# A gated scan over 512 tokens: pair products and 256 chained steps replaced by 16-token blocks with prefix products

## The reference, cut to the layer that is changed

The model is a chain of eight residual layers. The seventh, `L1_attn_b`, is a gated recurrence: each of 8 heads has a state of 16 numbers, and each token multiplies it by a 16x16 gate matrix and adds an input.

## Time and profile before

| what | value |
|---|---|
| time, median of 3 runs | 924.63 us (923.01 to 925.34) |
| profiled execution, span of the slowest core (core 0) | 924.2 us (cores: 916.8 to 924.2) |
| busy share of the span: PE, DVE, ACT, POOL | 57%, 77%, 46%, 26% |
| first projection of the gates starts | 626.43 us |
| walk over the pairs, first multiply to the projection of the states | 655.7 to 844.2 us |
| projection of the states (L1856), first and last start | 844.2 and 845.9 us |
| ACT activation of 128x1088 values (exponential, L1725), mean of one | 1112 ns |
| ACT copy of 128x264 products out of PSUM (L1753), mean of one | 392 ns |
| chain that ended last: share of DVE L1679, L1671 | 11%, 2% |

### The profile page before, as it was taken

How to read it: one execution, slowest core, us unless ns; L and a number is a source line. 1 busy time by engine, 2 the same in 40 slices (tenths; PEclk the granted TensorE clock), 3 DMA queues, 4 the chain that set the end, 5 groups by cost and what they waited for, 6 DMA issues and landing times.

```text
span 924.2 us, 16420 instructions; the slowest of 8 cores (916.8 to 924.2 us)
## 1 busy us (share of the span) xinstructions
PE 527.3 (57%) x5632; PEld 395.2 (43%) x5644; DVE 711.7 (77%) x2756; ACT 427.7 (46%) x1037; POOL 236.8 (26%) x263
## 2 busy tenths in 40 slices
PE   4899657767857677677599956015525222221521
PEld 2799335634733356247346744005524222221320
DVE  4986499779742986797646657866999999997786
ACT  2222445446511564465356629821544444331882
POOL 4563332053001520520100000002644445410000
PEclk9999687968955889799759976557655555555655
DMA  7430000000000000000000000000000000000000
GB/s 184 111 98 1 1 0 2 1 1 1 2 0 0 1 2 1 1 1 1 0 2 1 2 1 0 0 0 1 2 2 2 2 2 2 2 2 1 1 0 11
DMA packets 12602, 10.32 MB, mean 11 GB/s; under 512 B 6519, under 2 KB 11238, under 8 KB 12390
## 3 DMA queue, kind: packets, MB, share of 16 engines
q1 hardware_dynamic: 12518, 9.26, 3.7%
HBM read 9.00 MB, written 0.26 MB: 10 GB/s over the span
## 4 chain that ended last, share of the span: by engine, by line
DVE 24%; ACT 11%; PE 10%; issue 5%; POOL 1%; POOLq 0%; DVEq 0%; ACTq 0%
DVE arena L1679 11%; ACT arena L1473 6%; PE P L1335 3%; PE P L1321 3%; DVE arena L1671 2%; DVE arena L1649 2%; DVE arena L1637 2%; ACT arena L1744 1%; PE P L1311 1%; PE P L1313 1%; ACT L1473 1%; DVE arena L1429 1%; DVE arena L1594 1%; PE P L1813 1%; ACT arena L1479 1%
## 5 line engine op out<-in xcount | busy, mean ns | idle before, releaser
L1679 DVE SCALAR_TENSOR_TENSOR arena<-arena 128x33 f32<-128x33 f32 x512 | 128.5, 288 | 3.3
L1827 PE MATMUL P<-arena,masks 128*128 128x8 f32 x64 | 18.6, 365 | 118.1 <-issue 58.4
L1744 ACT ACTIVATE arena<-arena 32x256 f32<-32x256 f32 x128 | 52.8, 412 | 69.0 <-DVE arena L1649 67.8
L230 POOL TENSOR_TENSOR small<-small,minus_half 128x4 f32<-128x4 f32 x11 | 11.1, 1011 | 247.5 <-DVE small L941 239.3
L1429 DVE TENSOR_SCALAR_CACHE_REDUCE arena<-arena,route 1x512 f32<-1x512 f32 x90 | 66.0, 733 | 3.2
L1827 PEld LDWEIGHTS P<-arena,masks 128*128 128x128 f32 x64 | 15.8, 307 | 122.5 <-issue 59.3
L1473 ACT ACTIVATE arena<-arena,phase_bias 1x512 f32<-1x512 f32 x98 | 60.9, 706 | 11.3 <-DVE arena L1424 11.2
L473 PE MATMUL P<-arena 128*128 128x128 f32 (+1 forms) x448 | 53.5, 278 | 5.4 <-issue 3.6
L473 PEld LDWEIGHTS P<-arena 128*128 128x128 f32 x448 | 51.7, 192 | 7.5 <-issue 5.6
L1671 DVE STREAM_TRANSPOSE arena<-statesT 128x32 f32<-128x32 f32 x255 | 53.7, 211 | 0.0
L1594 POOL TENSOR_TENSOR arena<-arena 128x512 f32<-128x512 f32 x28 | 41.7, 1511 | 31.4 <-DVE arena L1679 30.3
(11 more groups left out here) (333 smaller groups left out, 1712.0 us busy)
## 6 DMA issues: line engine op xcount, KB each, us to landing
wqkv<-in_L_ffn_wqkv SPq DMA_DIRECT2D x1, 1536.0 KB
gwa<-in_gates_a SPq DMA_DIRECT2D x1, 1088.0 KB, 5.8
turnt<-in_rope SPq DMA_DIRECT2D x2, 512.0 KB, 7.5
masks<-in_masks SPq DMA_DIRECT2D x1, 896.0 KB, 7.8
w<-in_L_ffn_w SPq DMA_DIRECT2D x1, 682.0 KB
wwo<-in_L_ffn_wo SPq DMA_DIRECT2D x1, 512.0 KB
fw<-in_routed_w SPq DMA_DIRECT2D x1, 320.0 KB
x<-in_x SPq DMA_DIRECT2D x1, 256.0 KB, 3.1
```

The source lines that it names most:

```text
L1679: eng.scalar_tensor_tensor(out=scan_junk[:, 2 * odd + at % 2], in0=row, scalar=1.0, in1=matrix[:, g % 2, k], op0=ALU.mult, op1=ALU.mult, a ...
L1744: ins = eng.activation(g_blocks[rows, chunk % 2, :, PAD * block:PAD * block + PAD], g_oddT[rows, CHUNK_PAIRS * c:CHUNK_PAIRS * c + CHUNK_P ...
L1827: eng.matmul(products(chunk)[:, :, PAD], eye, g_odd[:, g % 2, CHUNK_PAIRS * c:CHUNK_PAIRS * c + CHUNK_PAIRS, PAD], start=True, stop=True)
```

```diff
-CHUNK = 16
...
-        ARENA = 18688
+        ARENA = 30080
...
-        GROUP, CHUNK_PAIRS = 64, 8
...
+        GROUP, BLOCK, WIDE = 64, 16, 32
+        GROUPS, BLOCKS, TILE_BLOCKS, GROUP_BLOCKS = N // GROUP, N // BLOCK, T // BLOCK, GROUP // BLOCK
+        LATER = BLOCK - 1
+        RAISED_SLOTS, PADDED_SLOTS, TURNED_SLOTS, PRODUCT_BANKS = 4, 2, 5, 3
...
+        SCAN_ORDER = {
+            "tensor": "gates 0, gates 1, gates 2, product.1 0, product.2 0, product.3 0, product.4 0, product.5 0, gates 3, product.1 1, product.6 0, product.2 1, "
...
+                "product.13 3, product.14 3, product.15 3, mix 2, mix 3",
+            "scalar": "exp 0, exp 1, masked 0, masked 1, exp 2, exp 3, masked 2, kept.1 0, kept.2 0, kept.3 0, exp 4, kept.4 0, masked 3, kept.5 0, exp 5, masked "
...
+                "kept.9 3, kept.15 2, kept.10 3, kept.11 3, kept.12 3, kept.13 3, pick 2, kept.14 3, kept.15 3, pick 3",
+            "vector": "max 0, max 1, less 0, less 1, sum 0, sum 1, max 2, less 2, max 3, less 3, sum 2, turned 0, turned 1, sum 3, max 4, less 4, max 5, less 5, "
+                "sum 4, turned 2, turned 3, sum 5, max 6, max 7, turned 4, less 6, less 7, sum 6, sum 7, turned 5, turned 6, step 0, row 1, step 1, row 2, "
+                "step 2, row 3, step 3, row 4, step 4, row 5, step 5, row 6, step 6, row 7, step 7, row 8, select 0, turned 7, step 8, row 9, step 9, row 10, "
...
+                "0, add 1, step 24, row 25, step 25, row 26, step 26, row 27, step 27, row 28, step 28, row 29, step 29, row 30, step 30, row 31, states 2, "
+                "select 3, weigh 3, states 3, add 2, add 3",
+            "pool": "scaled 0, scaled 1, scaled 2, scaled 3, scaled 4, scaled 5, scaled 6, scaled 7, weigh 0, weigh 1, weigh 2",
+        }
...
+        product_bank = lambda n: P[:, 5 + n % PRODUCT_BANKS, :]
         class Scan(Stage):
...
+            def in_order(self, eng, base, order, steps_):
+                eng.wait_ge(slot_free, base + SLOTS)
+                done = self.waits(eng)
+                for step in order.split(", "):
+                    (name, _, place), j = step.split()[0].partition("."), int(step.split()[1])
+                    steps_[name](done, j, *([int(place)] if place else []))
+            def weigh(self, eng, done, j, ready):
+                done("start_chosen", j)
+                done("ends_kept", j)
+                if j == 0:
+                    done("cleared", 1)
+                eng.tensor_tensor(g_prefix[:, blocks_of(j)], g_prefix[:, blocks_of(j)], scan_start[:, blocks_of(j), :].unsqueeze(2).broadcast_to([128, TILE_BLOCKS, BLOCK, CELL]),
+                                  ALU.mult).then_inc(signals[ready], 1)
             def vector(self, eng, run, base):
+                def maximum(done, g):
+                    done("projected", g // 2)
+                    done("gates_less", g - RAISED_SLOTS)
+                    eng.tensor_reduce(g_max[:, g % RAISED_SLOTS], group_logits(g)[:, 0:CELL].rearrange("p c t -> p t c"), AX.X, ALU.max).then_inc(signals["max"], 1)
+                def less(done, g):
+                    slot = g % RAISED_SLOTS
+                    done("gates_input", g - RAISED_SLOTS)
+                    eng.tensor_scalar(gv_[:, slot], group_logits(g)[:, CELL], 1.0, None, ALU.mult)
+                    done("scaled", g - RAISED_SLOTS)
+                    done("max", g)
+                    eng.tensor_tensor(ge[:, slot], group_logits(g)[:, 0:CELL].rearrange("p c t -> p t c"), over(g_max[:, slot], GROUP, CELL), ALU.subtract)\
+                        .then_inc(signals["gates_less"], 1)
+                def total(done, g):
+                    slot = g % RAISED_SLOTS
+                    done("exp", g)
+                    eng.tensor_reduce(g_divisor[:, slot], ge[:, slot], AX.X, ALU.add).then_inc(signals["sum_kept"], 1)
+                    done("sum_kept", g)
+                    eng.reciprocal(g_divisor[:, slot], g_divisor[:, slot]).then_inc(signals["reciprocal"], 1)
+                def turned(done, g):
+                    done("gates_padded", g)
+                    if g >= TURNED_SLOTS:
+                        done("prefix_product", product_place[(g - TURNED_SLOTS) // 2, LATER])
+                    eng.transpose(g_turned[:, g % TURNED_SLOTS].rearrange("p b t c -> p (b t c)"), g_padded[:, g % PADDED_SLOTS].rearrange("p t c -> p (t c)"))\
+                        .then_inc(signals["gates_turned"], 1)
+                def row(done, b):
+                    done("block_ended", b - 1)
+                    if b == 1:
+                        done("cleared", 0)
+                    eng.transpose(scan_row[:, b, 0:WIDE], scan_carry[:, b - 1:b].broadcast_to([128, WIDE])).then_inc(signals["row_turned"], 1)
+                def step(done, b):
+                    done("ends_kept", b // TILE_BLOCKS)
+                    if b == 0:
+                        done("cleared", 0)
+                    done("row_turned", b - 1)
+                    eng.scalar_tensor_tensor(out=scan_junk[:, b % 2], in0=scan_row[:, b], scalar=1.0, in1=scan_end[:, b], op0=ALU.mult, op1=ALU.mult,
+                                             accum_out=scan_carry[:, b:b + 1]).then_inc(signals["block_ended"], 1)
+                def select(done, j):
+                    done("start_halved", j)
+                    eng.scalar_tensor_tensor(out=scan_start[:, blocks_of(j), 0:SCAN_M], in0=scan_row[:, blocks_of(j), SCAN_M:WIDE], scalar=parity[:, 1:2],
+                                             in1=scan_start[:, blocks_of(j), 0:SCAN_M], op0=ALU.mult, op1=ALU.add).then_inc(signals["start_chosen"], 1)
+                def weigh(done, j):
+                    self.weigh(eng, done, j, "weighed")
+                def states(done, j):
+                    if j < POOL_WEIGHED:
+                        done("weighed_pool", j)
                     else:
+                        done("weighed", j - POOL_WEIGHED)
+                    eng.tensor_reduce(statesT[:, T * j:T * j + T], g_prefix[:, blocks_of(j)].rearrange("p b t c -> p (b t) c"), AX.X, ALU.add).then_inc(signals["states"], 1)
+                def add(done, j):
+                    done("out", j)
+                    eng.tensor_tensor(x[:, j, :], x[:, j, :], P[:, j, T * j:T * j + T], ALU.add).then_inc(slot_free, 1)
+                self.in_order(eng, base, SCAN_ORDER["vector"], {
+                    "max": maximum, "less": less, "sum": total, "turned": turned, "row": row, "step": step, "select": select, "weigh": weigh, "states": states, "add": add})
             def scalar(self, eng, run, base):
+                def exponentials(done, g):
+                    done("gates_less", g)
+                    eng.activation(ge[:, g % RAISED_SLOTS], ge[:, g % RAISED_SLOTS], ACT.Exp).then_inc(signals["exp"], 1)
+                def masked(done, g):
+                    done("scaled", g)
+                    done("gates_turned", g - PADDED_SLOTS)
+                    later = g_prefix[:, group_blocks(g), 1:BLOCK, 0:SCAN_M]
                     for e in range(2):
+                        out_ = g_padded[:, g % PADDED_SLOTS, :, SCAN_M * e:SCAN_M * e + SCAN_M].rearrange("p (b t) c -> p b t c", b=GROUP_BLOCKS)
+                        ins = eng.activation(out_, later, ACT.Copy, scale=parity[:, e:e + 1])
+                    ins.then_inc(signals["gates_padded"], 1)
+                def kept(done, j, place):
+                    n = product_place[j, place]
+                    done("prefix_product", n)
+                    product = product_bank(n)[:, 0:TILE_BLOCKS * CELL].rearrange("p (b c) -> p b c", b=TILE_BLOCKS)
+                    eng.activation(g_prefix[:, blocks_of(j), place, :], product, ACT.Copy).then_inc(signals["prefix_kept"], 1)
+                    if place == LATER:
+                        done("prefix_kept", n)
+                        ends = g_prefix[:, blocks_of(j), LATER, :]
+                        for e in range(2):
+                            eng.activation(scan_end[:, blocks_of(j), SCAN_M * e:SCAN_M * e + SCAN_M], ends[:, :, 0:SCAN_M], ACT.Copy, scale=parity[:, e:e + 1])
+                        eng.activation(scan_end[:, blocks_of(j), WIDE], ends[:, :, SCAN_M], ACT.Copy).then_inc(signals["ends_kept"], 1)
+                def pick(done, j):
+                    done("row_turned", TILE_BLOCKS * j + TILE_BLOCKS - 2)
+                    eng.activation(scan_start[:, blocks_of(j), 0:SCAN_M], scan_row[:, blocks_of(j), 0:SCAN_M], ACT.Copy, scale=parity[:, 0:1]).then_inc(signals["start_halved"], 1)
+                self.in_order(eng, base, SCAN_ORDER["scalar"], {"exp": exponentials, "masked": masked, "kept": kept, "pick": pick})
             def pool(self, eng, run, base):
+                def scaled(done, g):
                     if g == 0:
+                        eng.memset(scan_row[:, :, WIDE:WIDE + 1], 1.0)
+                        eng.memset(scan_row[:, 0, 0:WIDE], 0.0).then_inc(signals["cleared"], 1)
```

(145 more changed lines are left out.)

199 lines of the change are left out of this document (removed), and 10 rows, old and new, of the table SCAN_ORDER.

## The result

| | before | after |
|---|---|---|
| time, median of all runs | 924.99 us | 876.39 us |
| ratio after to before, 95% interval | | 0.948 (0.945 to 0.951) |
| profiled execution, span of the slowest core | 924.2 us | 875.1 us |
| stage of the scan, first projection to last addition | 626.4 to 846.6, 220 us | 623.6 to 797.4, 174 us |
| last layer behind it | about 78 us | about 78 us |

A forecast was written before the change was run, and what follows sets the result against it. VectorE was to bound the new scan stage: 103 us of work plus 10 for GpSimd, against 94 us for the products' path. With small waits the stage takes 121 us instead of 221, so 824 us, range 803 to 846.

The forecast's parts named there:

- The walk of 256 pairs: Scan stage before the change: VectorE busy 184.81 of 188.5 us, bounding a stage of about 221 us, all on the path.
- VectorE's work of 103 us: New scan stage on VectorE: 43 us of softmax work and small copies, transposes 24, chain 18, wide multiply, reductions and additions 18.
- 10 for GpSimd's interference: New scan stage: 10 us charged for GpSimd operations colliding with VectorE's work, of which some 40 us remain.
- The eight sums: New scan stage, VectorE: eight sums at 2.0 us each, within the about 43 us that includes maxima, subtractions and reciprocals.
- The eight transposes: New scan stage, VectorE: eight transposes of 1920 values, 2 to 4 us each, 24 us together.
- The wide multiply, the four reductions and the additions: New scan stage, VectorE: wide multiply, four reductions of 2176 values and additions, 18 us together.
- The 0.55 us of a chained step: New scan stage, VectorE: 32 chained steps at about 0.55 us each, 18 us together.
- The fill: New scan stage, products' path: first product after 25 us of projection, softmax, scaling and transposes of two groups.
- the tail: New scan stage, products' path: 12 us after the last product.
- Thirty rounds of two products at 1.9 us, 57 us: Products on TensorE: two tiles interleaved, each product about 0.9 us, 30 rounds at about 1.9 us, 57 us.
- The strongest way to the other side: Rival, products: slow TensorE-ScalarE hand-over, 60 products at 3.5 us without interleaving, stage 247 us, time 951 us; chance of slower 0.02.

## Why the prediction had the direction and missed the size

The forecast was 824 us with a range of 803 to 846; the kernel took 876.39. The main cause: TensorE's 60 prefix products are bounded by the delivery of its instructions. They are 2160 matmul calls, 8640 instructions, which arrive in 34 blocks of 16 KB, one every 3.8 us, so the products take 130 us. TensorE runs such a block in 1.9 us and then idles for about 2 us, in the middle of a product, for "issue", that is, for nothing that a semaphore explains. With half of the block matmuls, each over twice the columns, the kernel took 825.7 us; with every one split into two over the same columns, 985.35 us. Both changes also move TensorE's busy time the same way, by -21 and +64 us. So they alone don't tell delivery from the array's own time; a third change does: with the four small matmuls that put in the input column made into one large one, TensorE was busy for 33 us more and the kernel took 868.0 us, 8.4 us less.

- **The walk of 256 pairs bounds the stage, all of it is on the path, and its removal pays.** Right. VectorE's busy time fell from 711.7 to 583.7 us, and the stage from 220 to 174 us. The last layer stayed at 78 us.
- **VectorE's work of 103 us and 10 for GpSimd's interference is the longer path.** Wrong in size and place. VectorE was busy for 78.3 us of the stage, and the products set the pace. The eight sums took 1.27 us each where the term had 2.0, read from a row that reduced the other layout, with the 17 values of a token 64 apart (no run changed the layout alone). The eight transposes took 2.15 us each where the sum had 3; that figure doesn't follow from its row either, since thirty times the 0.20 us of the small transpose is 6. The wide multiply, the four reductions and the additions took 13 us where it had 18. The chained multiply took 0.19 us in the mean where it had taken up to 2.15 beside GpSimd; the charge of 10 us found nothing. The 0.55 us of a chained step came true, as from 771.53 to 772.09 us in the kernel after.
- **The fill is 25 us and the tail 12.** The fill was 5.5 us longer: the first product began 30.5 us after the first projection. The tail was near: the last addition ended 13 us after the last product.
- **Thirty rounds of two products at 1.9 us, 57 us.** This is the step that failed. It took 0.9 us a product from the time that matmuls took once they ran, and a product that nothing interrupted did take about 0.95 us of it at the granted clock of 0.50 (1.2 GHz, the lower level). But 60 of them need 2160 calls of four instructions, and nothing in the sum counted those. Measured: 130 us, of them 52 in which TensorE idled for issue. TensorE's busy time in that stretch was 72.8 us, 6 of them for a projection of gates, and its waits for ScalarE's copies 4.9 us. The page of before gave no clear sign of it. It puts 58.4 us of idle time ahead of the first matmul of a pair product to issue:

```profile
L1827 PE MATMUL P<-arena,masks 128*128 128x8 f32 x64 | 18.6, 365 | 118.1 <-issue 58.4
...
L1831 PE MATMUL P<-arena 128*32 128x33 f32 x2048 | 35.3, 245 | 0.0
```

But these are seven waits of 4.2 to 10.4 us, never among the 64 matmuls that follow, and each ends 9 us or more after the last packet of TensorE's instruction queue has come in; the stalls of the kernel after end 1.2 to 1.6 us behind one. So they were something else, and no run shows what. What the trace of before did show is the rate: 16 packets in the 188.5 us of the walk, one in 12 us, where 8640 instructions in 57 us need one in 1.7 us, a rate that the walk had never asked for.

- **The strongest way to the other side was a slow hand-over to ScalarE and back, with products that don't interleave.** That mechanism wasn't there: with every product cut loose from the one before, the time fell by only 6.5 us. What was there cost 130 us for the products instead of 57, where the rival had named 210, and came from TensorE's own instructions.

That the forecast number, 824 us, is what the kernel takes with half the matmuls (825.7 us) doesn't prove its terms: two of them, VectorE's total of 103 us and GpSimd's charge of 10, were too large by 35 us together, and the products' own was too small by 73.

## What to carry to other kernels

Count instructions as well as busy time: where a stage is to be made of many small matmuls, divide the instructions of the engine by the time the rest allows, and compare with the blocks that the instruction queue of the DMA view delivers (here 254 records each 3.75 us, 14.6 us per 1000). An idle stretch "for issue" in the middle of a run of matmuls, at an equal number of records each time and just behind a packet of that queue, is this limit. Not every wait for issue is: the ones of the kernel before were up to 10.4 us long and stood 9 us or more behind the last packet. The cure is fewer and wider instructions: even a larger, slower matmul in place of four small ones gained 8.4 us.

## What the runs showed of the hardware that wasn't expected

- Where TensorE waited for its instructions, the blocks came one per 3.7 to 3.8 us in the mean (the shortest spacing in any of the six traces is 3.25 us), whether the block took 1.9 us to run or 3.2; a packet's own transfer is a part of that (1.8% of 16 engines over 131 us, in 34 packets, is 1.1 us each).
- In the trace of the kernel after the period falls into three parts: a packet begins 1.0 to 1.8 us after TensorE has started the block before, takes 0.9 to 1.4 us, and its block starts 1.2 to 1.6 us after it has come in; the medians are 1.2, 1.2 and 1.4 us. With one block on its way at a time, counted from the start of the block before and not from its end, they add up to the 3.8 us. What sets the first and the last of them no run shows.
- TensorE's granted clock was 0.55 in the mean of the products, near its lower level of 1.2 GHz, while the engine stopped for 2 us in each 3.8. It didn't decide the time: with the input column as one 128x128 matmul the clock was 0.55 as well, TensorE was busy for 100 of 120 us instead of 73 of 130.5, and the time was shorter.
